# Cross-attention with a character branch on eight cores: last rows and keys-behind-Wq moved in TensorE's opening, constants issued from ScalarE

## The chip, the cores and the metric

One Trainium2 chip, eight cores, one launch. Each core takes four of the 32 batches; the weights are repeated on every core and no core talks to another. The metric is the device time in microseconds of the slowest core. In the tables of the profile PE is TensorE's matmuls, PEld its weight loads, DVE VectorE, ACT ScalarE, POOL GpSimd, SP SyncE; SPq is the time SyncE takes to issue a transfer.

## The reference

Shapes: x is 32x128x320, the context 32x128x192; 8 heads of 40; the last 4 context rows are the "ca" rows.

```python
enc = encoder_hidden_states[:, :end_pos, :]          # 124 rows
ca = encoder_hidden_states[:, end_pos:, :]           # last 4 rows
query = hidden_states @ Wq
hs = _mha(query, enc @ Wk, enc @ Wv)                 # branch A
ca_q1 = jnp.einsum('btc,th->bch', ca, Wq_ca)[:, indices, :]
ca_hs1 = _mha(ca_q1, residual, residual)             # branch B: x is key and value
ca_q2 = ca_hs1 @ Wq
ca_hs2 = _mha(ca_q2, ca @ Wk_ca, ca @ Wv_ca)         # branch C: 4 keys
out = (hs + ca_hs2) @ Wout + b_out + residual
```

## The kernel before

It is written engine by engine: one program each for SyncE, GpSimd, TensorE, ScalarE and VectorE, in an order set by hand, tied by semaphores. A wait that comes early in an engine's program holds back all that stands behind it on that engine.

**Opening (batch 0).** float32 operands are used in two parts. ScalarE rounds a tensor to its high part (`round_x`, `copy(m.wq_h...)`, all shown at the helper's line L793); VectorE or GpSimd subtracts to get the low part. TensorE projects the first queries (`project_first_queries`, L498 to L503): Wq comes in three chunks, each with its own transfer, rounding and subtraction (`wq_l`, L992). Besides the 320 query columns this gives 32 columns that belong to branch B. Those are split into bfloat16 parts (`high_key_parts`, `key_residue`, `middle_key_parts`, `low_key_part`), put beside the queries (`place_key_parts`, written to `q_nat`), transposed (`transpose_queries`, L537), and stacked by VectorE into `m_st` (`stack_keys`, L1025). ScalarE then copies the transposed queries to `qT` (`copy_queries`). `scores_B` (L575) needs `m_st` and `c_st`; the latter is made on VectorE by `stack_queries` from `c_raw`, for batch 0 early, for batches 1 to 3 after the shifts of batch 0 (L1002 to L1009).

**Keys of branch A** (`project_keys`, L526 to L530): for two batches at once, 20 matmuls of 256 columns in two halves. They wait for `wk_l` (VectorE, L1174, after ScalarE's `wk_h` after the transfer of Wk) and for the split context (`c_h`, `c_l`). In the kernel before, half 0 stands behind the query projection, then the transposes, then half 1, then `scores_B`.

**Last rows** (`last_rows`, L548): ca times Wk_ca and ca times Wv_ca, 12 small matmuls each in the trace; VectorE masks them per head into `k2blk` and `v2blk` (`mask_last_rows`, L1040). `keys_behind_wq` (L559, 24 matmuls) multiplies `k2blk` by Wq transposed; ScalarE's `place_g` copies the result, in `b_bank`, to `g`, which `scores_C` (L614) of every batch reads. `values_through_wout` multiplies `v2blk` by Wout.

**Loop over batches.** TensorE's program of batch b holds scores_B, values, (from b = 1) the products of batch b-1, scores_A, the transposed maxima, the next batch's query projection, the shifted scores of B, transposed scores of A, products of B, the next batch's `transpose_queries`, and scores_C. `scores_B` of batch 1 is the second pair of L575.

**Transfers.** All are issued by SyncE in the order of its program: xT of batch 0, three chunks of Wq (176 KB each), cT of batches 0 and 1 (256 KB), Wk (320 KB), the constants, twice `c_raw` (48 KB each, 24 partitions), Wv, caT, Wk_ca, Wv_ca, and the rest.

`WARM_UP` = 8 matmuls of 512 columns on a zeroed tile (L711) precede everything on TensorE.

## Time and profile before

| what | value |
|---|---|
| median of 3 runs | 74.34 us (73.71 to 74.41) |
| the profiled execution's own time | 74.45 us |
| its span, slowest core (core 1) | 72.6 us |
| spans of cores 0 to 7 | 72.4, 72.6, 71.3, 71.5, 71.8, 72.2, 71.9, 71.5 us |
| mean granted clock, cores 0 and 1 / cores 2 to 7 | 0.99 / 0.95 |
| busy share of the span on core 1 | PE 88%, PEld 74%, DVE 70%, ACT 57%, POOL 37% |

The span runs from the first to the last instruction of a core; 1.85 us of the profiled time lie around it. Matmuls overlap in the records, so a "busy" TensorE is not one at its peak: the distance from one start to the next is what a matmul costs in a row. The granted clock of 1.00 is 2.4 GHz and 0.50 is 1.2 GHz.

### The profile page before, as it was taken

To read this page: it belongs to the slowest core of one execution; us is meant where nothing else is said; L and a number is where in the kernel's file an instruction comes from. 1 tells how busy PE (TensorE), PEld (TensorE's weight loads), DVE (VectorE), ACT (ScalarE), POOL (GpSimd) and SP (SyncE) were. 2 spreads that over 40 slices of the span, in tenths; PEclk is the share of its full clock that TensorE was granted. 3 is DMA by queue.
4 is the path that set the end of the run, shared out by engine and by line. 5 is a ranking of instruction groups with operands and counts; after the bars stand their busy time and mean duration, and the time that the engine had idled before them with its cause. 6 is when DMAs were issued, how large, how long until landed. Compare 5 with 4: busy or idle time off the path is not lost.

```text
span 72.6 us, 1731 instructions; the slowest of 8 cores (71.3 to 72.6 us)
## 1 busy us (share of the span) xinstructions
PE 64.2 (88%) x620; PEld 53.6 (74%) x620; DVE 50.8 (70%) x142; ACT 41.2 (57%) x97; POOL 26.9 (37%) x47
## 2 busy tenths in 40 slices
PE   4978636999999999899999999999999998996940
PEld 1325216998899998798977998978997996893720
DVE  3063249375769998409999833999957899799950
ACT  5252448535093858997359973439990477823100
POOL 5995000000647210288490476354066466000000
PEclk9999999999999999999999999999999999999996
DMA  0968999999982000005162002000003000000023
GB/s 5 234 143 260 286 240 241 259 288 295 384 320 78 5 0 0 0 0 179 29 170 86 0 0 99 0 0 0 0 0 98 6 0 0 0 9 0 0 74 107
DMA packets 4608, 7.07 MB, mean 97 GB/s; under 512 B 840, under 2 KB 3016, under 8 KB 4600
## 3 DMA queue, kind: packets, MB, share of 16 engines
q1 hardware_dynamic: 4600, 6.96, 33.4%
q8 instruction: 5, 0.08, 0.5%
q14 instruction: 3, 0.02, 0.2%
HBM read 5.98 MB, written 0.98 MB: 96 GB/s over the span
## 4 chain that ended last, share of the span: by engine, by line
PE 55%; DVE 21%; DMA 10%; issue 4%; SPq 3%; ACT 2%; DVEq 0%
DMA wk<-in_wk 10%; PE s_bank L636 6%; PE r L473 5%; PE t_bank L645 4%; PE r L537 4%; DVE maxA L1047 4%; PE a_bank L661 4%; PE b_bank L614 3%; PE r L474 3%; PE b_bank L606 3%; DVE shift L1080 3%; PE a_bank L548 2%; PE s_bank L575 2%; SPq L340 2%; PE r L476 2%
## 5 line engine op out<-in xcount | busy, mean ns | idle before, releaser
L445 POOL TENSOR_TENSOR p_lo<-pA,p_hi 124x512 f16<-124x512 f32 x6 | 7.0, 1165 | 11.6 <-ACT p_hi L856 10.6
L1047 DVE TENSOR_REDUCE maxB<-s_bank 128x4 f32<-128x512 f32 x8 | 5.3, 679 | 2.2 <-PE s_bank L575 2.1
L419 POOL TENSOR_TENSOR x_l<-xT,x_h 128x256 fp32r<-128x256 f32 x3 | 2.2, 732 | 11.8 <-ACT x_h L793 11.6
L1047 DVE TENSOR_REDUCE maxA<-s_bank 128x4 f32<-128x496 f32 x8 | 5.3, 664 | 1.0 <-PE s_bank L636 1.0
L636 PE MATMUL s_bank<-kT,qT 64*128 64x124 f32 x64 | 5.7, 284 | 0.0
L848 ACT ACTIVATE pB<-t_bank 128x512 f32<-128x512 f32 x8 | 4.3, 592 | 2.0 <-PE t_bank L593 2.0
L1080 DVE TENSOR_TENSOR shift<-s_bank,maxA 128x496 f32<-128x496 f32 x8 | 5.4, 670 | 0.0
L645 PE MATMUL t_bank<-ident,shift 128*124 128x128 f32 x32 | 4.9, 276 | 0.3 <-DVE shift L1080 0.3
L636 PEld LDWEIGHTS s_bank<-kT,qT 64*128 64x128 f32 x64 | 4.8, 187 | 0.3 <-issue 0.2
L1025 DVE SCALAR_TENSOR_TENSOR m_st<-r,const 128x512 bf16<-128x512 f32 x4 | 3.0, 751 | 2.9 <-PE r L537 2.8
L853 ACT ACTIVATE pA<-t_bank 124x512 f32<-124x512 f32 x8 | 4.7, 592 | 0.3 <-PE t_bank L645 0.3
L856 ACT ACTIVATE p_hi<-t_bank 124x512 f16<-124x512 f32 x8 | 4.8, 597 | 0.0
L432 POOL TENSOR_TENSOR v_lo<-v_res,v_mid 124x320 bf16<-124x320 f32 x4 | 3.1, 772 | 3.9 <-ACT v_mid L793 3.9
L711 PE MATMUL s_bank<-warm 128*128 128x512 bf16 x8 | 3.6, 631 | 1.0 <-DVE warm L974 1.0
L429 POOL TENSOR_TENSOR v_res<-v_nat,v_hi 124x320 f32<-124x320 f32 x4 | 3.1, 769 | 3.7 <-ACT v_nat L793 3.6
L661 PE MATMUL a_bank<-v_hi,p_hi 124*128 124x41 bf16 x32 | 4.4, 182 | 0.0
L606 PE MATMUL b_bank<-pB,x 128*64 128x128 f32 x64 | 4.4, 278 | 0.0
L661 PE MATMUL a_bank<-v_mid,p_lo 124*128 124x41 bf16 x32 | 4.4, 181 | 0.0
L661 PE MATMUL a_bank<-v_hi,p_lo 124*128 124x41 bf16 x32 | 4.4, 180 | 0.0
L661 PE MATMUL a_bank<-v_lo,p_hi 124*128 124x41 bf16 x32 | 4.4, 180 | 0.0
L661 PE MATMUL a_bank<-v_mid,p_hi 124*128 124x41 bf16 x32 | 4.4, 180 | 0.0
L645 PEld LDWEIGHTS t_bank<-ident,shift 128*124 128x124 f32 x32 | 3.6, 139 | 0.6 <-DVE shift L1080 0.5
(192 smaller groups left out, 214.7 us busy)
## 6 DMA issues: line engine op xcount, KB each, us to landing
x<-in_x SPq DMA_DIRECT2D x4, 256.0 KB, 9.6
xT<-in_xT SPq DMA_DIRECT2D x4, 192.0 KB, 8.3
out<-y SPq DMA_DIRECT2D x4, 160.0 KB, 1.9
wq<-in_wq SPq DMA_DIRECT2D x3, 176.0 KB, 4.3
cT<-in_cT SPq DMA_DIRECT2D x2, 256.0 KB, 7.8
wqT<-in_wqT SPq DMA_DIRECT2D x1, 512.0 KB, 7.2
wout<-in_wout SPq DMA_DIRECT2D x1, 480.0 KB, 9.4
vw<-vw_parts SPq DMA_DIRECT2D x3, 160.0 KB, 3.1
```

The source lines that it names most:

```text
L445: g.tensor_tensor(m.p_lo[0:SE, u, :, :], m.pA[0:SE, u, :, :], m.p_hi[0:SE, u, :, :], ALU.subtract).then_inc(s.p_split, 1)
L473: mm(dst, act_h(k), w_h[:, k, :], start=(k == 0), stop=False)
L606: last = mm(m.b_bank[slot_rows(u), ch * S:(ch + 1) * S], m.x[:, b, 2 * ch + u, :], m.pB[:, u, ch, :], start=True, stop=True)
L636: last = mm(m.s_bank[u][:, ch * SE:(ch + 1) * SE], m.qT[slot_rows(u), b % 2, ch, :], m.kT[slot_rows(u), b // 2, ch, at:at + SE], start=Tru ...
L645: last = nc.tensor.transpose(m.t_bank[u][0:SE, ch * S:(ch + 1) * S], m.shift[:, u, ch, :], m.ident[:, :])
L661: last = mm(m.a_bank[:, h * (D + 1):(h + 1) * (D + 1)], p[0:SE, u, ch, :], val[0:SE, b % 2, h, :], start=(n == 0), stop=(n == len(pairs) - 1))
L711: mm(m.s_bank[0][:, :], m.warm[:, :], m.warm[:, 0:1].to_broadcast([128, 512]), start=True, stop=True)
L848: nc.scalar.activation(m.pB[:, u, :, :], blocks(m.t_bank[u], S, PAIRS), ACT.Exp).then_inc(s.expB_made, 1)
L853: nc.scalar.activation(m.pA[0:SE, u, :, :], blocks(m.t_bank[u], SE, PAIRS), ACT.Exp).then_inc(s.expA_made, 1)
L856: nc.scalar.activation(m.p_hi[0:SE, u, :, :], blocks(m.t_bank[u], SE, PAIRS), ACT.Exp).then_inc(s.p_hi_made, 1)
L1047: v.tensor_reduce(dst, scores, AX.X, ALU.max).then_inc(sem, 1)
L1080: v.tensor_tensor(m.shift[:, u, :, :], scores_of_A(u), over(m.maxA[:, u, :], SE), ALU.subtract).then_inc(s.shifted, 1)
```

## The change

- SyncE's list is reordered: caT, Wk_ca and Wv_ca come directly behind Wq, then cT, Wk, then Wq transposed, Wv, xT and cT of later batches, x. The constants, `last_mask` and the two `c_raw` transfers are issued by ScalarE instead, ahead of its table load; the `c_raw` ones wait for VectorE's memset of `c_raw`.
- TensorE: 18 warm-up matmuls of 256 columns instead of 8 of 512; 3 and 4 more ahead of the second and third chunk of Wq. Both `last_rows` go around `transpose_queries`, both halves of `project_keys` behind `scores_B` of batch 0, and `keys_behind_wq` behind them, ahead of the values. `transpose_maxima(0)` now waits for `g_placed`.
- ScalarE: the chain of the query parts up to `copy_queries(0)` stands directly behind Wq's rounding, ahead of `wk_h`; the rounding of the context goes to VectorE (a copy of 128x512); `place_g` goes ahead of `copy_values(0)`; the rounding of Wout and v2 goes behind the exponentials of batch 0.
- VectorE: `stack_queries` for batch 0 stands between the second and the third `wq_l`. That for batches 1 to 3 goes to GpSimd as six operations (`stack_later_queries`), as do the split of the context and of Wv.

```diff
-WARM_UP = 8
+WARM_UP, WARM_COLS = 18, 256
+WARM_BEFORE_CHUNK = (3, 4)
 # SyncE
+            sp.dma_start(m.caT[:], caT).then_inc(s.ca_loaded, 16)
+            sp.dma_start(m.wkca[:], wkca).then_inc(s.ca_loaded, 16)
+            sp.dma_start(m.wvca[:], wvca).then_inc(s.wvca_loaded, 16)
             sp.dma_start(m.cT[:, 0, :, :], cT[0]).then_inc(s.cT_loaded[0], 16)
             sp.dma_start(m.wk[:, :, :], wk).then_inc(s.wk_loaded, 16)
-            sp.dma_start(m.const[:, :], const).then_inc(s.const_loaded, 16)
-            sp.wait_ge(s.c_zeroed, 1)
...
 # ScalarE
+            act.dma_start(m.const[:, :], const).then_inc(s.const_loaded, 16)
+            at = HEAD_MASK + (NX - 1) * HEADS
+            act.dma_start(m.last_mask[SLOT:128, :], const[0:SLOT, at:at + HEADS]).then_inc(s.last_mask_loaded, 16)
+            act.wait_ge(s.c_zeroed, 1)
+            for slot in range(2):
+                at = SLOT * slot + D
+                act.dma_start(m.c_raw[at:at + NM * T, :, :], c_rows).then_inc(s.c_loaded, 16)
             act.wait_ge(s.p3_zeroed, 1)
             nc.scalar.activation(m.p3[:, 0:1], m.p3[:, 0:1], ACT.Exp).then_inc(s.table_loaded, 1)
...
-            round_context(0)
+            high_key_parts(0)
+            middle_key_parts(0)
+            copy_q(0)
+            place_key_parts(0)
+            copy_queries(0)
             act.wait_ge(s.wk_loaded, 16)
...
             copy_keys(0, 0, m.t_bank[0])
-            copy_queries(0)
+            round_x(1)
             copy_keys(0, 1, m.t_bank[1])
-            round_x(1)
             round_context(1)
-            act.wait_ge(s.wout_loaded, 16)
-            copy(m.wout_h[:, 0:NX - 1, :], m.wout[:, 0:NX - 1, :], s.wout_rounded)
-            copy(m.wout_h[:, NX - 1, :], m.wout[:, NX - 1, :], s.wout_rounded)
+            place_g()
...
+                exp_B(b, 0)
+                exp_B(b, 1)
+                if b == 0:
+                    act.wait_ge(s.wout_loaded, 16)
+                    copy(m.wout_h[:, 0:NX - 1, :], m.wout[:, 0:NX - 1, :], s.wout_rounded)
+                    copy(m.wout_h[:, NX - 1, :], m.wout[:, NX - 1, :], s.wout_rounded)
                     round_v2()
 # TensorE, batch 0
                 scores_B(b)
                 if b == 0:
-                    last_rows(0, m.wkca, m.a_bank)
+                    pe.wait_ge(s.wk_zeroed, 4)
+                    pe.wait_ge(s.wk_split, 2)
+                    project_keys(0, 0, m.t_bank[0])
+                    pe.wait_ge(s.wk_split, 4)
+                    project_keys(0, 1, m.t_bank[1])
+                    keys_behind_wq()
                 project_values(b)
...
 # GpSimd, new
+            def stack_later_queries():
+                span = slice(1, B)
+                pool.wait_ge(s.c_loaded, 32)
+                pool.wait_ge(s.const_loaded, 16)
+                g.tensor_copy(m.c_hi[:, span, :], m.c_raw[:, span, :]).then_inc(s.c_later, 1)
+                pool.wait_ge(s.c_later, 1)
+                g.tensor_scalar(m.c_res[:, span, :], m.c_hi[:, span, :], m.const[:, RES_SIGN:RES_SIGN + 1], None,
+                                ALU.mult).then_inc(s.c_later, 1)
+                pool.wait_ge(s.c_later, 2)
+                g.tensor_tensor(m.c_res[:, span, :], m.c_res[:, span, :], m.c_raw[:, span, :], ALU.add
+                                ).then_inc(s.c_later, 1)
...
+            stack_later_queries()
+            split_context(0)
+            split_value_weights()
             split_x(1)
 # VectorE
+            stack_first_queries()
+            low_part(m.wq, m.wq_h, m.wq_l, NX, s.wq_rounded, s.wq_split, SCALE, range(NX - 1, NX))
+            key_residue(0)
+            low_key_part(0)
+            dve.wait_ge(s.cT_loaded[0], 16)
+            v.tensor_copy(m.c_h[:, 0, :, :], m.cT[:, 0, :, :]).then_inc(s.c_rounded, 1)
+            stack_keys(0)
             low_key_weights(0)
```

How the order moves, in the rows of the two programs. TensorE before, from the end of the query projection on (`wk` rows are keys, `q_nat` the transposes, `caT` the last rows; x6 counts the program's matmuls):

```order
L503 MATMUL r<-wq_l,x_h 128x352 [waits wq_split]
L526 MATMUL t_bank<-c_h,wk_h 128x256 [waits c_low,c_split,wk_split,wk_zeroed]
L527 MATMUL t_bank<-c_h,wk_l 128x256
...
L537 MATMUL r<-ident,q_nat 128x128 [waits q_copied,m_placed,ident_made,wk_split]
L537 MATMUL r<-ident,q_nat 128x128 x3
L526 MATMUL t_bank<-c_h,wk_h 128x256 [waits c_split,c_low]
...
L575 MATMUL s_bank<-m_st,c_st 128x512 [waits c_stacked,m_stacked,ones_made,ident_bf_made]
L575 MATMUL s_bank<-m_st,c_st 128x512
L548 MATMUL a_bank<-caT,wkca 128x16 [waits ca_loaded]
```

The same place of the changed program:

```order
L535 MATMUL r<-wq_l,x_h 128x352 [waits wq_split]
L581 MATMUL a_bank<-caT,wkca 128x16 [waits ca_loaded]
L581 MATMUL a_bank<-caT,wkca 128x16 x5
L569 MATMUL r<-ident,q_nat 128x128 [waits m_placed,q_copied,ident_made]
L569 MATMUL r<-ident,q_nat 128x128 x3
L581 MATMUL r<-caT,wvca 128x16 [waits wvca_loaded,ca_loaded]
L581 MATMUL r<-caT,wvca 128x16 x5
L607 MATMUL s_bank<-m_st,c_st 128x512 [waits c_stacked,m_stacked,ones_made,ident_bf_made]
L607 MATMUL s_bank<-m_st,c_st 128x512
L558 MATMUL t_bank<-c_h,wk_h 128x256 [waits c_low,c_split,wk_split,wk_zeroed]
```

The keys now stand behind both last rows, the transposes and the first scores. VectorE before, from the low parts of Wq on:

```order
L992 SCALAR_TENSOR_TENSOR wq_l<-wq,wq_h 128x352 [waits wq_rounded] x2
L992 SCALAR_TENSOR_TENSOR wq_l<-wq,wq_h 64x352 [waits wq_rounded]
L1165 TENSOR_TENSOR c_l<-cT,c_h 128x256 [waits c_rounded]
L1168 TENSOR_TENSOR c_h<-cT,c_h 64x256
L1174 SCALAR_TENSOR_TENSOR wk_l<-wk,wk_h 128x4x40 [waits wk_rounded]
L1174 SCALAR_TENSOR_TENSOR wk_l<-wk,wk_h 64x4x40
L1014 TENSOR_TENSOR m_res<-r,m_parts 128x32 [waits m_hi_made]
```

And in the changed program:

```order
L1024 SCALAR_TENSOR_TENSOR wq_l<-wq,wq_h 128x352 [waits wq_rounded] x2
L1034 CAST c_hi<-c_raw 128x128 [waits const_loaded,c_loaded]
L1036 SCALAR_TENSOR_TENSOR c_res<-c_hi,const,c_raw 128x128 [waits c_step]
L1039 CAST c_mid<-c_res 128x128 [waits c_step]
L1041 SCALAR_TENSOR_TENSOR c_st<-c_mid,const,c_res 128x128 [waits c_step]
L1024 SCALAR_TENSOR_TENSOR wq_l<-wq,wq_h 64x352 [waits wq_rounded]
L1046 TENSOR_TENSOR m_res<-r,m_parts 128x32 [waits m_hi_made]
```

The four operations of the first stack have moved in front of the third low part of Wq, on which the query projection ends.

## Rows read from the trace of the kernel before

**Rows 1.** Chain that ended last, core 1: start us, us, engine or transfer, tile, line.
```profile
2.58 0.43 SPq L341
...
3.05 7.29 DMA wk<-in_wk
...
12.50 0.21 PE t_bank L529
...
14.00 0.85 PE r L537 x4
...
32.53 0.32 PE s_bank L575 x2
...
43.61 0.11 PE r L529
```
**Rows 2.** Timeline of TensorE, core 1: start us, busy us, instruction, [idle before it, releaser].
```profile
1.00 3.60 PE L711 MATMUL s_bank<-warm 128*128 128x512 bf16 x8 [1.00 <-DVE warm L974]
...
11.53 0.55 PE L526 MATMUL t_bank<-c_h,wk_h 128*128 128x256 f32 x1 [1.88 <-DVE wk_l L1174]
...
20.54 1.46 PE L548 MATMUL r<-caT,wvca 96*128 96x16 f32 x12
...
24.97 0.41 PE L473 MATMUL r<-wq_h,x_h 128*128 128x352 f32 x1
...
29.45 0.63 PE L537 MATMUL r<-ident,q_nat 128*128 128x128 f32 x4 [0.28 <-ACT q_nat L793]
```
**Rows 3.** Busy us (instructions) per stretch on core 3; behind POOL the granted clock.
```profile
4.90:8.30 3.40, 1.97 (x7) 1.05 (x7) 1.15 (x3) 1.30 (x3) 1.49 (x3) 1.00 0.90 239
8.30:11.70 3.40, 1.87 (x5) 1.22 (x6) 2.65 (x10) 2.27 (x7) 0.00 (x0) 0.50 0.97 261
...
63.80:67.20 3.40, 2.63 (x22) 1.87 (x18) 3.17 (x13) 0.72 (x2) 0.00 (x0) 1.00 0.00 0
```
**Rows 4.** Timeline of ScalarE, core 1.
```profile
0.74 1.28 ACT L861 ACT_TABLE_LOAD   x1 [0.74 <-PEq L1369]
...
11.11 0.23 ACT L793 ACTIVATE m_parts<-r 128x96 bf16<-128x96 f32 x1
...
12.15 0.36 ACT L793 ACTIVATE q_nat<-m_parts 128x192 f32<-128x192 bf16 x1
...
15.67 0.60 ACT L793 ACTIVATE qT<-r 128x512 f32<-128x512 f32 x1 [1.04 <-DVE m_st L1025]
...
20.61 1.08 ACT L793 ACTIVATE wout_h<-wout 128x640 fp32r<-128x640 f32 x2
...
24.73 1.06 ACT L848 ACTIVATE pB<-t_bank 128x512 f32<-128x512 f32 x2
```
**Rows 5.** Timeline of ScalarE, core 0, where two chunks of Wq land together.
```profile
7.21 1.03 ACT L793 ACTIVATE wq_h<-wq 128x352 fp32r<-128x352 f32 x2 [2.40 <-DMA wq<-in_wq]
```
**Rows 6.** Timeline of VectorE, core 1.
```profile
6.50 0.53 DVE L992 SCALAR_TENSOR_TENSOR wq_l<-wq,wq_h 128x352 fp32r<-128x352 f32 x1 [1.03 <-ACT wq_h L793]
8.42 0.52 DVE L992 SCALAR_TENSOR_TENSOR wq_l<-wq,wq_h 64x352 fp32r<-64x352 f32 x1 [1.40 <-ACT wq_h L793]
...
24.95 0.95 DVE L1007 CAST c_mid<-c_res 128x384 bf16<-128x384 f32 x1
...
59.61 0.77 DVE L1133 TENSOR_TENSOR sh<-s,max 128x32 f32<-128x32 f32 x1
```
**Rows 7.** Timeline of GpSimd, core 1.
```profile
1.54 0.29 POOL L388 CAST ident_bf<-ident 128x128 bf16<-128x128 f32 x1
...
6.09 0.36 POOL L451 MEMSET wout_l<- 64x320 f32 x1
...
24.90 0.78 POOL L432 TENSOR_TENSOR v_lo<-v_res,v_mid 124x320 bf16<-124x320 f32 x1 [1.64 <-ACT v_mid L793]
...
59.46 1.68 POOL L439 TENSOR_TENSOR xb<-x,bias 128x320 f32<-128x320 f32 x2
```
**Rows 8.** The page's transfer rate in 40 slices of 1.8 us, core 1.
```profile
GB/s 5 234 143 260 286 240 241 259 288 295 384 320 78 5 0 0 0 0 179 29 170 86 0 0 99 0 0 0 0 0 98 6 0 0 0 9 0 0 74 107
```

More of the change, by code:

```diff
@@ L424, in split_x, with split_value_weights @@
                 pool.wait_ge(s.x_split, b + 1)
+            def stack_later_queries():
[9 more added lines that the diff above has]
+                                ).then_inc(s.c_later, 1)
+                pool.wait_ge(s.c_later, 3)
+                g.tensor_copy(m.c_mid[:, span, :], m.c_res[:, span, :]).then_inc(s.c_later, 1)
+                pool.wait_ge(s.c_later, 4)
+                g.tensor_scalar(m.c_st[:, span, :], m.c_mid[:, span, :], m.const[:, LOW_SIGN:LOW_SIGN + 1], None,
+                                ALU.mult).then_inc(s.c_later, 1)
+                pool.wait_ge(s.c_later, 5)
+                g.tensor_tensor(m.c_st[:, span, :], m.c_st[:, span, :], m.c_res[:, span, :], ALU.add
+                                ).then_inc(s.c_later_stacked, 1)
+                pool.wait_ge(s.c_later_stacked, 1)
+            def split_value_weights():
+                for k, (rows, chunks) in enumerate(((slice(0, 128), slice(0, NC - 1)), (slice(0, SLOT), slice(NC - 1, NC)))):
+                    pool.wait_ge(s.wv_rounded, k + 1)
+                    g.tensor_tensor(m.wv_l[rows, chunks, :], m.wv[rows, chunks, :], m.wv_h[rows, chunks, :], ALU.subtract
+                                    ).then_inc(s.wv_split, 1)
             def split_values(b):
@@ L468, in _, with keep_warm @@
             mm = nc.tensor.matmul
+            def keep_warm(n):
+                for _ in range(n):
+                    mm(m.s_bank[0][:, 0:WARM_COLS], m.warm[:, :], m.warm[:, 0:1].to_broadcast([128, WARM_COLS]),
+                       start=True, stop=True)
             def split_chain(dst, act_h, act_l, w_h, w_l, n, chunks):
@@ L843, in copy_queries, with place_g @@
                 copy(m.qT[:, b % 2, :, :], blocks(m.r0, 128, PAIRS), s.qT_copied)
+            def place_g():
+                act.wait_ge(s.g_made, 1)
+                act.wait_ge(s.g_zeroed, 1)
+                for u in range(2):
+                    copy(m.g[slot_rows(u), :, :, u, 0:HT].rearrange("p b c n -> p c b n"),
+                         m.b_bank[slot_rows(u), :].rearrange("p (c b n) -> p c b n", c=PAIRS, b=B),
+                         s.g_placed, scale=SCALE)
             def exp_B(b, u):
@@ L910, in round_v2 @@
                 copy(m.v2_h[:, :, :], m.v2blk[:, :, :], s.v2_rounded)
-            def place_g():
-                act.wait_ge(s.g_made, 1)
-                act.wait_ge(s.g_zeroed, 1)
-                for u in range(2):
-                    copy(m.g[slot_rows(u), :, :, u, 0:HT].rearrange("p b c n -> p c b n"),
-                         m.b_bank[slot_rows(u), :].rearrange("p (c b n) -> p c b n", c=PAIRS, b=B),
-                         s.g_placed, scale=SCALE)
             for b in range(B - 1):
@@ L993, in low_part, with stack_first_queries @@
                                            ALU.mult, ALU.subtract).then_inc(split, 1)
-            low_part(m.wq, m.wq_h, m.wq_l, NX, s.wq_rounded, s.wq_split, SCALE, range(NX))
-            def stack_queries(n):
-                span, at = c_span[n], 3 * n
+            low_part(m.wq, m.wq_h, m.wq_l, NX, s.wq_rounded, s.wq_split, SCALE, range(NX - 1))
+            def stack_first_queries():
+                span = slice(0, 1)
                 dve.wait_ge(s.c_loaded, 32)
```

112 lines of the change are left out of this document (39 added, 73 removed).

## The prediction

> **What bounds the kernel now.** I read three views first: the chain of waits, TensorE's timeline, and the windows with the granted clock. The chain says that the first 11.5 us belong to transfers: the last one it follows is Wk, issued at 3.05 and landed at 10.34, and the keys start at 11.53 [rows 1, 2]. From there to the second pair of scores_B at 32.53 the reader sees TensorE on nearly every row of its timeline; its idle time in that stretch is the 0.28 us ahead of the transposes at 29.45 [rows 2]. So the opening is bound by what lets the keys start, and the 21.0 us from 11.53 to 32.53 by TensorE's own work. Behind 32.53 the change moves no instruction, and I carry that part over as it is: the time changes by what the scores_B of batch 1 moves.
>
> The clock is the third view. A key matmul of 256 columns costs 0.21 us of distance at the start and 0.11 late in the kernel [rows 1]: 1.2 and 2.4 GHz. Core 3 shows it in the granted clock: 1.00 in 4.9:8.3, with TensorE busy 1.97 of 3.40 us, then 0.50; in 63.8:67.2, busy 2.63, it stays at 1.00 [rows 3]. Core 1, the slowest, ran its warm-up of eight times 512 columns in 3.60 us, the 1.2 GHz level [rows 2].
>
> **What the change adds up to.** Call E the end of the third `wq_l` on VectorE, with which the query projection can finish; before it is 8.42 + 0.52 = 8.94 [rows 6]. All is built on core 1.
>
> *From E to the keys.* In the new order the keys hang behind the whole query chain, since ScalarE copies the queries ahead of rounding Wk. Step by step: the last matmul 0.5 (an estimate: 352 columns at 1.2 GHz are 0.29, and about as long until its end releases ScalarE); the key parts from the first copy to the last, 11.11 to 12.51, 1.40; transposes 0.63 at the high clock [rows 2]; from the end of the transposes (14.85 [rows 1]) to the copy at 15.67 0.82, which holds `m_st`; the copy 0.60 [rows 4]; from a landed Wk to the first key matmul 11.53 - 10.34 = 1.19; hops 0.1. Sum 5.2: the keys start at E + 5.2 instead of 11.53. Wk itself is no longer in front. It lands behind 12 + 240 + 240 KB more from SyncE and 115 KB from ScalarE, 607 KB or 0.62 MB; at 240 to 286 GB/s [rows 8] that is 2.2 to 2.6 us, so near 12.8, and it is wanted at E + 4.0.
>
> *What leaves TensorE's path behind the keys.* Transposes 0.85, the first scores 0.32 (as the second pair) and two last rows of 1.46 [rows 1, 2]: 4.1 us now run ahead of the keys, inside waits. The cover is real only while the chain's waits are longer than the work; the last rows stand ahead of the transposes, and their 1.46 fits in the 1.40 of key parts with 0.1 over.
>
> *The clock.* The longer warm-up (4,608 columns at 1.2 GHz, 3.84 us, ending at 4.84) and seven fillers put 0.8 to 1.6 us of work into the gaps in which core 3 fell from 1.00. If the clock stays high, 20 key matmuls save 0.1 each: 2.0 us. If not, nothing.
>
> *What comes instead.* For batch 1's transposes ScalarE must exponentiate (1.06), round Wout (1.08, until now done at 20.61) and v2 (0.5, by the rounding of a similar size [rows 5]), and make the key parts. Before, it began the exponentials at 24.73 and had the parts ready for 29.45: 4.7 us with the two copies of g in them [rows 2, 4]. New work of 1.6 replaces those copies and some idle time, so it stays near 4.5, while TensorE has only 3.7 us of work between the shifted scores and the transposes, because keys_behind_wq no longer stands there (24.97 to 29.17 is 4.2 [rows 2]; about three query matmuls of it, 0.5, now run earlier). That leaves 0.8 us idle, and up to 1.6 if GpSimd's v_lo (0.78 [rows 7]) holds up VectorE's part of that chain. I take 1.2 instead of 0.28: +0.9.
>
> Sum: the second scores_B comes at E + 5.2 + 21.0 - 4.1 - 2.0 + 0.9 = E + 21.0, and the time changes by E + 21.0 - 32.53 = **E - 11.5**. Everything hangs on E.
>
> *E without interference.* The 115 KB from ScalarE now travel among the chunks of Wq: 0.12 MB at about 250 GB/s, +0.45. So E would be 9.4 and the gain 2.1. ScalarE issues its four transfers (0.43 each by SyncE's [rows 1]) ahead of the table load of 1.28 [rows 4]; its first rounding comes about 0.5 later, near 4.1, and the first chunk of Wq is rounded by about 5.1. The second chunk's rounding ended at 6.50 before [rows 6], so this is covered; with slots twice as long (+1.7) it would cost some 0.3.
>
> The Trainium skill ("DMA: Bandwidth & Descriptors", section "Issuing engines are not separate DMA queues") says that transfers from several engines run on the same 16 DMA engines and interleave, and that only issue time is saved. By it the 0.45 is due in full; only SyncE issues here before, so no row shows it.
>
> *E with GpSimd beside it.* GpSimd is free at 6.45 [rows 7] and then runs six operations of 384 columns. A two-input one of 320 columns takes 0.78 [rows 7], so 0.93; a one-input one of 128 takes 0.29 [rows 7], so between 0.29 and 0.87, say 0.65. Together 4.5 us, from 6.5 to about 11.5, exactly where VectorE wants the second `wq_l`, the four stack operations and the third `wq_l`. What such company costs is in the trace: the cast c_mid starts at 24.95, beside v_lo (24.90 to 25.68), and ends at 25.90, 0.22 after it; the subtraction sh, 32 columns, takes 0.77 from 59.61 and ends at 60.38, just behind the first of two GpSimd additions of 0.84 [rows 6, 7]. VectorE stood still until GpSimd's operation was over, once with one input and once with two. So each VectorE operation that comes while GpSimd works waits for its end. On core 1: second `wq_l` 6.50 to 7.03, GpSimd's cast until about 7.7, then c_hi and c_res together until 8.1, GpSimd until 8.75, c_mid and c_st until 9.2, then either the third `wq_l` at once (E = 9.7) or after a 0.93 addition (E = 10.6). On core 0 the second chunk lands only at 7.21 [rows 5], and the same play starts a microsecond later: E near 11. The slowest core counts; I take E = 10.5, a change of -1.0. Ends: 9.4 (no meeting) and 13.0 (all of the remaining 4.5 us of GpSimd and VectorE's own 1.6 in a row from 7.0).
>
> The own time of the profiled execution is 74.45 (span 72.6 plus 1.85), 0.1 above the median of 74.34. Forecast: 74.45 - 1.0 = 73.4.
>
> **Rivals.**
>
> 1. *Full gain.* VectorE's short operations slip through between GpSimd's, or `c_raw` lands so that they do not meet; the clock is high. For it: GpSimd needs a wait between any two of its own. Against: both start on the same transfers. E = 9.4: 74.45 - 2.1 = 72.3.
> 2. *Slower: VectorE waits behind every one of GpSimd's operations.* Place: the six operations from 6.5 on. It decides from E above 11.5. At E = 12 to 13, +0.5 to +1.5; and TensorE, idle for three microseconds ahead, would run the last rows at the low clock, where 1.46 could be 2.9 and push the transposes by up to 1.4. Price taken +1.3: 75.7. The Trainium skill has it so ("SBUF — State Buffer", section "SBUF: two separate sides"): the port pair is an exclusive lock held for a whole instruction, against VectorE operations in a 2-port mode or with two SBUF inputs. The two rows above agree with it (0.95 and 0.77).
> 3. *The clock is lost in the waits.* Last rows are small matmuls with gaps around them, and core 3 fell with more than half of a stretch busy [rows 3]. Then the keys run at 0.21: 73.4 + 2.0 = 75.4. Against: core 3 kept it near the end at 2.63 of 3.40 busy, and the fillers bring the opening near that.
> 4. *It does not do what it says.* The chunks of Wq land a microsecond late behind ScalarE's transfers (`c_raw` goes to few partitions), E becomes about 11.3, and the work moved into waits only pays for the later start: 74.2.
>
> **How the numbers follow.** Forecast with E from 9.9 to 11.1: 0.38, its own range 72.9 to 74.1. Rival 1: 0.17; rival 2: 0.20; rival 3: 0.15; rival 4: 0.10. One per cent, 0.74 us, is about what a measurement of this kernel can tell from no change. Faster (below 73.6) takes 0.23 of the forecast, 0.17 of rival 1 and 0.02 of rival 3 (cores that keep the clock for part of the keys): 0.42. Same takes 0.15, 0.05 of rival 3 and 0.10 of rival 4: 0.30. Slower is the rest, 0.28. The range reaches from just below rival 1, 71.9, to just below rival 2, 75.6.
>
> **What would show it.** In the new profile: the third `wq_l` ends between 9.9 and 11.1, with VectorE rows of 0.35 stretched to 0.7 or more where a GpSimd row lies beside them (a short one there refutes the collision); the keys start 5.2 us behind it, on `wk_l`, not on Wk's transfer; key matmuls 0.11 apart (0.21 means rival 3); about 1.2 us idle ahead of batch 1's transposes, released by ScalarE; scores_B of batch 1 near 31.5. Wrong would be the whole sum if TensorE were found waiting for something not in it, `g_placed` at the maxima or Wq transposed at keys_behind_wq, or if the part behind scores_B of batch 1 did not keep its length.

## The result and the profile after

| | before | changed |
|---|---|---|
| median of the runs | 74.38 us (73.71 to 74.45, 4 runs) | 80.25 us (79.83 to 80.47, 4 runs) |
| ratio | | 1.079, 95% interval 1.067 to 1.091 |
| span of the slowest core in the profiled execution | 72.6 us | 78.5 us (core 0) |
| spans of its eight cores | 71.3 to 72.6 | 74.0 to 78.5 |

Slower by 5.9 us, where 1.0 less was forecast, and outside the range. Here and below a ratio is taken over the undisturbed executions alone (neither group of four cores over 1% longer than the other at a lower clock, and the time within 1.5% of the kernel's fastest), while the medians in us are over all executions. The page of the changed kernel, core 0: its first line, the clock in 40 slices of 2 us, and the row of Wq's transfers (the last number is the median from issue to landing).

```profile
span 78.5 us, 1768 instructions; the slowest of 8 cores (74.0 to 78.5 us)
...
PEclk9999555555556999999999999999999999999999
...
wq<-in_wq SPq DMA_DIRECT2D x3, 176.0 KB, 6.6
```

The row PEclk has the clock at its lower level, 1.2 GHz, from 8 to 24 us. TensorE's timeline on core 0 has the whole loss in ten rows; its counterparts of before are in [rows 2].

```profile
0.98 3.87 PE L497 MATMUL s_bank<-warm 128*128 128x256 bf16 x18 [0.98 <-DVE warm L1006]
...
12.66 0.66 PE L535 MATMUL r<-wq_l,x_h 128*128 128x352 f32 x1 [1.30 <-DVE wq_l L1024]
13.12 2.58 PE L581 MATMUL a_bank<-caT,wkca 96*128 96x16 f32 x12
15.54 1.09 PE L569 MATMUL r<-ident,q_nat 128*128 128x128 f32 x4
16.42 2.58 PE L581 MATMUL r<-caT,wvca 96*128 96x16 f32 x12
18.94 0.61 PE L607 MATMUL s_bank<-m_st,c_st 64*128 64x512 bf16 x2
19.48 0.58 PE L558 MATMUL t_bank<-c_h,wk_h 128*128 128x256 f32 x1
...
23.91 3.39 PE L591 MATMUL b_bank<-k2blk,wqT 128*128 128x128 f32 x24
...
35.32 0.63 PE L569 MATMUL r<-ident,q_nat 128*128 128x128 f32 x4 [1.14 <-ACT q_nat L822]
...
38.33 0.39 PE L607 MATMUL s_bank<-m_st,c_st 64*128 64x512 bf16 x2
```

VectorE and GpSimd on the same core, where E, the end of the third `wq_l`, is made (before: [rows 6, 7]):

```profile
8.79 0.68 DVE L1024 SCALAR_TENSOR_TENSOR wq_l<-wq,wq_h 128x352 fp32r<-128x352 f32 x1 [2.48 <-ACT wq_h L822]
9.39 0.45 DVE L1034 CAST c_hi<-c_raw 128x128 bf16<-128x128 f32 x1
9.88 1.11 DVE L1036 SCALAR_TENSOR_TENSOR c_res<-c_hi,const,c_raw 128x128 f32<-128x128 bf16 x1
11.02 0.47 DVE L1039 CAST c_mid<-c_res 128x128 bf16<-128x128 f32 x1
11.52 0.35 DVE L1041 SCALAR_TENSOR_TENSOR c_st<-c_mid,const,c_res 128x128 bf16<-128x128 bf16 x1
11.79 0.82 DVE L1024 SCALAR_TENSOR_TENSOR wq_l<-wq,wq_h 64x352 fp32r<-64x352 f32 x1
```
```profile
7.91 0.50 POOL L425 CAST c_hi<-c_raw 128x384 bf16<-128x384 f32 x1 [1.23 <-issue]
8.51 1.25 POOL L427 TENSOR_SCALAR c_res<-c_hi,const 128x384 f32<-128x384 bf16 x1
9.84 0.99 POOL L430 TENSOR_TENSOR c_res<-c_res,c_raw 128x384 f32<-128x384 f32 x1
10.90 0.50 POOL L433 CAST c_mid<-c_res 128x384 bf16<-128x384 f32 x1
11.51 1.40 POOL L435 TENSOR_SCALAR c_st<-c_mid,const 128x384 bf16<-128x384 bf16 x1
```

E is 12.61, against 8.79 on this core before. `c_res` on VectorE began with GpSimd's addition (9.84 to 10.83) and ended 0.16 behind it; `c_mid` (11.02 to 11.49) ended 0.09 behind GpSimd's cast.

The forecast was E + 21.0 for the second scores_B, with E = 10.5: 31.5. They came at 38.33, 6.8 later, and the span is 78.5 where 71.6 was forecast. The 6.8 divide so: E 2.1; from E to the keys 6.87 instead of 5.2, 1.7; from the keys to the second scores_B 18.85 instead of 15.8, 3.05. Behind them nothing moved: 72.6 - 32.46 = 40.1 before, 78.5 - 38.33 = 40.2 after.

On every other core the same three terms can be read. Where E was early (cores 1, 5, 6: 9.2 to 9.9) the span is 74.0 to 74.2; where it was late (cores 0, 2, 4: 12.3 to 12.9), 77.6 to 78.5. Core 1, on which the whole sum was built, has E = 9.88, which its own part of the working allowed (9.7 or 10.6), and still its second scores_B came at 34.00, 24.1 behind E and not 21.0: its keys lay 0.21 apart. So a late E is not all of the loss.

### The profile page after: what moved, and what is told of

It reads as the page before. It is cut to its first block, busy times and chain, and to the rows that moved or that the text cites. A ratio compares the mean times of both kernels' runs of the same rounds, so it can differ in the third digit from the quotient of the medians.

```text
span 78.5 us, 1768 instructions; the slowest of 8 cores (74.0 to 78.5 us)
## 1 busy us (share of the span) xinstructions
PE 68.3 (87%) x637; PEld 58.5 (74%) x637; DVE 49.1 (63%) x135; ACT 40.2 (51%) x96; POOL 35.8 (46%) x57
## 4 chain that ended last, share of the span: by engine, by line
PE 51%; DVE 20%; ACT 12%; DMA 8%; issue 4%; SPq 1%
DMA wq<-in_wq 8%; PE b_bank L591 4%; PE r L503 4%; PE t_bank L679 3%; PE r L581 3%; PE a_bank L581 3%; PE s_bank L670 3%; PE r L569 3%; PE b_bank L640 3%; PE r L504 2%; PE b_bank L648 2%; ACT p_hi L894 2%; PE a_bank L695 2%; DVE maxA L1079 2%; DVE shift L1112 2%
## 5 line engine op out<-in xcount | busy, mean ns | idle before, releaser
L497 PE MATMUL s_bank<-warm 128*128 128x256 bf16 x25 | 5.5, 396 | 1.0 <-DVE warm L1006 1.0
L1101 DVE TENSOR_TENSOR c_full<-b_bank,c_st 128x128 bf16<-128x128 f32 x4 | 1.1, 286 | 7.2 <-PE b_bank L616 7.2
L497 PEld LDWEIGHTS s_bank<-warm 128*128 128x128 bf16 x25 | 3.2, 141 | 2.4 <-DVE warm L1006 1.0
```

Of the source, the lines that this page charges most:

```text
L497: mm(m.s_bank[0][:, 0:WARM_COLS], m.warm[:, :], m.warm[:, 0:1].to_broadcast([128, WARM_COLS]), start=True, stop=True)
```

## The experiments

My theory after the result: three causes, GpSimd beside VectorE (E late), the clock (last rows and transposes at 1.2 GHz on the way to the keys, then the keys at 0.21), and ScalarE's transfers (chunks of Wq late). The rival was that the order itself loses, with the keys behind the whole query chain. The time is that of the slowest of eight cores, so one core that lost its clock sets a run. I therefore also give the middle core, the median span over all cores and executions of a kernel: 72.0 before (71.8 to 72.2 in the groups of runs below), 76.7 changed (75.0 to 76.9 in its four executions taken one by one).

**1. GpSimd waits.** The changed kernel, in which GpSimd's six operations wait for the third `wq_l`:

```diff
+            pool.wait_ge(s.wq_split, NX)
             stack_later_queries()
             split_context(0)
```


> The changed kernel, but GpSimd starts its six stack operations only when the third wq_l is made. Theory A (collision, then clock): E, the end of the third wq_l, which was 9.2 to 12.9 over the cores, falls to what the chunks of Wq allow, 9.2 to 10.3; with it the slowest span falls from 78.5 to 76 or less, the time from 80.25 to 77 to 78. Theory B (the transfers from ScalarE alone make the chunks late and so set E): E stays above 11 on four cores and the time within 1% of 80.25.

79.07 us, ratio 1.059 (1.051 to 1.066), middle core 76.2; 77 to 78 was expected. E fell to 9.0 to 10.9: the collision is real. But the keys came at 17 to 18.6, 8 us behind E. Core 2, TensorE, then GpSimd:

```profile
18.63 0.55 PE L559 MATMUL t_bank<-c_h,wk_h 128*128 128x256 f32 x1 [0.83 <-POOL c_h L409]
```
```profile
10.98 0.50 POOL L425 CAST c_hi<-c_raw 128x384 bf16<-128x384 f32 x1 [4.32 <-DVE wq_l L1025]
...
17.76 0.72 POOL L409 TENSOR_TENSOR c_h<-cT,c_h 64x256 fp32r<-64x256 f32 x1
```

The wait only handed the delay on: the split of the context, which the keys need, stands behind the six operations on GpSimd.

**2. Longer fillers.** 8 and 6 warm-up matmuls ahead of the second and third chunk instead of 3 and 4, and more in the later waits:

```diff
-WARM_BEFORE_CHUNK = (3, 4)
+WARM_BEFORE_CHUNK = (8, 6)
...
+                    if k == NX - 1:
+                        keep_warm(10)
...
             project_first_queries()
+            keep_warm(3)
...
+                    keep_warm(8, m.b_bank)
                     pe.wait_ge(s.wk_zeroed, 4)
```


> The changed kernel with more fillers on the zeroed tile: 8 and 6 ahead of chunks two and three, 10 ahead of the wait for the third wq_l, 3 ahead of the transposes, 8 ahead of the keys. The GpSimd operations stay where they are. Theory A: the clock stays high on most cores, last rows cost 1.5 instead of 2.6 and a key matmul 0.11 instead of 0.21, so 2 to 3 us off: 77 to 78. If the clock is not the second half of the loss (theory C: the loss is all of it the later E), the fillers change nothing or cost up to 0.5: 80 to 81.

78.59 us, ratio 1.056 (1.047 to 1.065), middle core 73.2: 3.5 less than the changed kernel. Most cores ran their keys 0.115 apart, and E stayed late on the cores that GpSimd holds up (12.77 on core 0, 12.31 on core 4, the slowest). The fillers have a price of their own: on core 1 E was 9.75, but the last matmul of the projection stood behind ten fillers until 11.62, and the keys came 7.4 behind E. Over the cores it was 5.6 to 7.4.

**3. Both.** The edits of 1 and 2 together.

> Both edits together. Theory A: both causes gone, E 9.2 to 10.3 and the high clock from about 5 us on: 74.0 to 75.0, about the kernel before. If only one of the causes is real, it gives what that edit alone gives, 77 to 78.

78.81 us, ratio 1.050 (1.037 to 1.063), middle core 75.2; the 74.0 to 75.0 expected were missed. E at 8.9 to 9.7 and the keys at 16.8 to 18.0: the split of the context again.

**4. ScalarE's issues alone.** The kernel before, with const, last_mask and c_raw issued by ScalarE ahead of its table load and nothing else changed:

```diff
+            act.dma_start(m.const[:, :], const).then_inc(s.const_loaded, 16)
...
+                act.dma_start(m.c_raw[at:at + NM * T, :, :], c_rows).then_inc(s.c_loaded, 16)
             act.wait_ge(s.p3_zeroed, 1)
```


> The kernel before with one part of the change: the constants, last_mask and both c_raw transfers issued by ScalarE ahead of its table load, all else in SyncE's old order. Theory A says that this alone delays the second and third chunk of Wq by 0.4 to 1.2 us (they landed at 7.1 and 7.7 before, 8.3 and 9.2 in the changed kernel on the slowest cores), which Wk's transfer still covers here: within 1% of before, 74.0 to 75.0. Theory B (the transfers are the main loss): the keys start 1 us or more later and the time is 75.5 or more.

75.91 us, ratio 1.015 (1.007 to 1.024), middle core 72.9, 1.0 more than before: theory B's side, where I had expected Wk's transfer to cover it. ScalarE on core 1:

```profile
1.76 1.17 ACTq L859 DMA_DIRECT2D c_raw<-in_c_rows  x2
2.96 1.28 ACT L861 ACT_TABLE_LOAD   x1 [2.96 <-issue]
...
4.49 0.52 ACT L786 ACTIVATE x_h<-xT 128x384 fp32r<-128x384 f32 x1
...
11.96 0.83 ACT L786 ACTIVATE wk_h<-wk 128x320 fp32r<-128x320 f32 x2 [1.43 <-DMA wk<-in_wk]
```

The table load starts at 2.96 instead of 0.74 [rows 4]. Wk landed at about 11.9, 1.6 behind the 10.34 of [rows 1]. Over the eight cores Wk, issued at 3.1 in both kernels, took 7.3 to 8.9 us to land instead of 6.5 to 7.3: 0.4 to 2.2 later, 1.1 in the mean. The 115 KB that now travel ahead of it, and stood behind it before, are 0.45 us by the rate of the page. E came 0.5 later in the mean (9.1 against 8.6), which is the 0.45 that I had charged.

**5. GpSimd's six operations behind its splits.** 

```diff
-            stack_later_queries()
             split_context(0)
             split_value_weights()
             split_x(1)
+            stack_later_queries()
```


> The changed kernel with GpSimd's six operations for the stack of batches 1 to 3 moved behind its splits of the context, of Wv and of x of batch 1, so that GpSimd is idle while VectorE works on the query chain, and the split of the context waits for nothing of GpSimd's own. If the later start of the keys is the collision between GpSimd and VectorE (theory): the third wq_l ends at 9.2 to 10.4 on every core instead of up to 12.9, c_res on VectorE is back at 0.35 us, the keys start 5.8 to 6.9 us behind it, so at 15.5 to 17.0, the clock is still lost (keys 0.21 apart at the start), and the time is about 76.5 us, a ratio near 1.03. If the transfers of Wq from the opening are what is late (rival): E stays above 11 on the slow cores and the time near 79 to 80. A second rival: the six operations now meet VectorE's later work and give the gain back behind the keys; then the keys start early but the second scores_B stay above 36.

78.87 us, ratio 1.057 (1.048 to 1.066), middle core 75.4. E at 9.0 to 10.1, keys at 14.2 to 17.0, clock low: E and keys as the first theory has them, but a time 2.4 us above its 76.5. The profiled execution (77.73) is 1.2 above it, the others more; in the profiled one seven cores also wait 0.2 to 1.4 us for GpSimd at the second key projection, behind the six operations that now stand there.

**6. The same with moderate fillers** (6 and 5 ahead of the chunks, 4 ahead of the last matmul of the projection, 3 behind it, 6 ahead of the keys).

> The kernel with GpSimd's later stack moved behind, plus more matmuls of the warm-up kind in TensorE's waits: 6 and 5 ahead of the second and third chunk of Wq, 4 ahead of the last matmul of the query projection, 3 behind it, 6 ahead of the keys. Theory (the rest of the loss is the clock, low through last rows, transposes and the first keys): last rows take 1.46 instead of 2.58 us, the keys start at 15.2 to 16 and lie 0.115 apart, the second scores_B come 16.3 us behind them at about 32, and the time is 73.8 to 74.5 us, a ratio of 0.99 to 1.00: the change without its two defects is worth nothing or little. Rival (the order itself costs, since the whole chain of the queries stands ahead of the keys): the clock is high and the time is still above 75.5.

78.58 us, with 75.83 to 81.19 from run to run, so that no ratio can be given; middle core 73.7. Expected were 73.8 to 74.5; the rival, over 75.5 at a high clock, has the numbers. In the profiled execution five cores are at full clock; core 5 of it, TensorE:

```profile
11.00 1.41 PE L583 MATMUL a_bank<-caT,wkca 96*128 96x16 f32 x12
...
15.48 0.36 PE L560 MATMUL t_bank<-c_h,wk_h 128*128 128x256 f32 x1
...
27.30 0.36 PE L560 MATMUL r<-c_h,wk_h 128*128 128x256 f32 x1 [1.85 <-POOL c_h L409]
```

E is 10.33 here, and the keys start 5.15 behind it, as the sum has it. A new wait of 1.85 us stands at 27.30: GpSimd's six operations now lie in front of the second context's split. On core 2, where this wait is 2.82 us, the granted clock fell behind it from 1.00 to 0.69.

**7. The six operations back on VectorE, four of them, behind the masks of the last rows, with the fillers of 6.**

```diff
+                    stack_later_queries()
                 fill_queries(b)
```


> The changed kernel with both of its suspected defects out: the later stack is back on VectorE (four operations, behind the masks of the last rows, where VectorE idled 2.5 us in the run with the stack behind the splits), and the same additional fillers keep TensorE's clock. The order and the transfers of the change stay. Theory (collision and clock are the whole loss, the order itself is neutral): third wq_l at 9 to 10.8, keys 5.2 us behind it where the clock holds, so at 14.2 to 16, 0.115 apart, no wait of 1.85 us for the second context's split at the second key projection, second scores_B 16.3 us behind the keys at 30.5 to 32.3, time 73.2 to 74.5, a ratio of 0.98 to 1.00. Rival (the clock can't be held through last rows and transposes in every run, whatever fills the waits): the ratio stays at 1.02 or more, and cores that lose the clock start their keys 6 us and more behind the third wq_l.

Ratio 1.001 (0.995 to 1.007), middle core 72.0, that of before. But this ratio rests on three of twelve executions. In the other nine the loss sits on one to four single cores, which took 73.5 to 79.3 us, while the rest took 70.6 to 73.1. The median of all twelve is 76.38, 2.2% above the 74.72 of before, whose 23 executions all lie between 74.16 and 75.43. So the middle core is back, and the slowest core, which is the metric, mostly is not. That is the rival's side of the expectation. Core 2, with the clock at full from the warm-up on:

```profile
14.34 0.35 PE L538 MATMUL t_bank<-c_h,wk_h 128*128 128x256 f32 x1
...
27.63 0.63 PE L549 MATMUL r<-ident,q_nat 128*128 128x128 f32 x4 [1.11 <-ACT q_nat L804]
...
30.64 0.39 PE L587 MATMUL s_bank<-m_st,c_st 64*128 64x512 bf16 x2
```

E is 9.20, so keys at E + 5.14 and 1.11 idle ahead of the transposes, as in the sum; second scores_B 16.3 behind the keys, 0.5 more than its 15.8; and a span of 70.7 on this core. On core 7 the second chunk was rounded only at 8.85, TensorE idled 1.03 us, and the keys started at 18.11, the first half of them 0.21 apart (span 75.4).

**8. VectorE's stack alone.** As 7 with the change's own warm-up.

> The changed kernel with only the later stack taken from GpSimd and given back to VectorE (four operations behind the masks of the last rows); the warm-up, the orders and the transfers are those of the change. Theory (the two losses are separate and about add up: fillers alone took the ratio from 1.079 to 1.056, both together to 1.00): the third wq_l ends at 9 to 10.8 on every core, the clock is lost in the waits, the keys start 5.8 to 6.9 us behind it at 0.21 us apart, and the ratio is 1.02 to 1.04. Rival (they only bite together: with the query chain on time the change's own fillers hold the clock): ratio 1.00 to 1.01.

78.02 us beside 74.16 before in the same runs (too uneven for an interval; the quotient of the medians is 1.052), middle core 74.5. VectorE, core 1, whose second chunk was rounded at 8.26, as on core 0 of the changed kernel:

```profile
8.79 0.53 DVE L1002 SCALAR_TENSOR_TENSOR wq_l<-wq,wq_h 128x352 fp32r<-128x352 f32 x1 [2.44 <-ACT wq_h L800]
...
9.49 0.35 DVE L1014 SCALAR_TENSOR_TENSOR c_res<-c_hi,const,c_raw 128x128 f32<-128x128 bf16 x1
...
10.41 0.51 DVE L1002 SCALAR_TENSOR_TENSOR wq_l<-wq,wq_h 64x352 fp32r<-64x352 f32 x1
```

E is 10.92 without GpSimd beside it, 12.61 with it: the collision costs 1.7 us from the same start. The ratio of the medians is above the 1.02 to 1.04 expected; on none of the cores did the keys keep the high clock throughout, though E was 8.8 to 11.1. The middle cores make a table of four:

| middle core, us | the change's fillers | more fillers |
|---|---|---|
| stack on GpSimd | 76.7 | 73.2 |
| stack on VectorE | 74.5 | 72.0 |

The fillers at the lower right are those of run 6, at the upper right the somewhat more of run 2. Before is 72.0. The fillers give 3.5 or 2.5, the stack 2.2 or 1.2. The two together are the whole loss of the middle core, 4.7 us, and roughly they add up: each is there without the other.

**9. Constants by SyncE, with 6.** Directly behind Wq's chunks, and VectorE's first stack behind the third `wq_l`.

> As the kernel with the later stack moved behind and the additional fillers, but the constants and the two loads of c_raw are issued by SyncE directly behind the chunks of Wq, none by ScalarE, and VectorE makes the first stack behind the third wq_l instead of ahead of it. Theory (ScalarE's four issues delay x_h by 0.9 us and their transfers delay the chunks of Wq by about 1 us): x_h is rounded near 3.5, the third wq_l ends at 8.4 to 9.2, the keys start about 1 us earlier than in the kernel with ScalarE's issues, and the time is 0.8 to 1.2 us lower. Rival: c_raw now lands so late, or the stack stands so long in front of the key residue on VectorE, that the keys start no earlier: the times agree within 0.4 us.

78.47 us, ratio 1.035 (1.025 to 1.044), middle core 75.0, which is worse than 6, where 0.8 to 1.2 less was expected. E fell to 7.3 to 9.0 as expected, but the keys stayed at 14.7 to 18.2. TensorE, core 3:

```profile
11.10 2.23 PE L590 MATMUL a_bank<-caT,wkca 96*128 96x16 f32 x12 [1.39 <-DMA wkca<-in_wkca]
```

The last rows now waited for their transfer, the transposes behind them, and the clock fell.

**10. Constants by SyncE, with 7,** behind Wk's rows for the last rows, and the first stack behind the low key part.

> The changed kernel with the later stack on VectorE and the additional fillers, and the constants and c_raw issued by SyncE behind Wk's rows for the last rows (none by ScalarE), with the first stack on VectorE behind the low key part. Theory (ScalarE's issues cost about 1 us of the query chain's start, here as in the kernel before): third wq_l at 7.3 to 9, the first last rows may still wait for their transfer, which ends near 10.5 to 11; the keys start near 13.5 to 14.5 instead of 14.3 to 16.1, and the ratio is 0.98 to 0.99. Rival (behind the query chain the next transfer, Wk's rows for the last rows, is what the chain waits for, and the gap costs the clock): no gain over the kernel with ScalarE's issues, 1.00 or more.

74.95 us, ratio 1.016 (1.008 to 1.023), middle core 71.8; the rival was right. E 7.6 to 8.7, keys at 13.9 to 14.8, 5.8 to 6.6 behind it. VectorE, core 1, directly in front of `m_st` (12.03):

```profile
11.69 0.43 DVE L1215 CAST c_h<-cT 128x512 fp32r<-128x512 f32 x1 [0.73 <-DMA cT<-in_cT]
```

The transposes were over at about 11; VectorE, in order, stood for the context's transfer, which only the keys need. An E that is 1 to 2 us earlier brings little here: the next transfer holds the chain.

**11. The last rows behind the projected keys,** with 5.

```diff
-            last_rows(0, m.wkca, m.a_bank)
             pe.wait_ge(s.ident_made, 1)
             transpose_queries(0)
-            last_rows(1, m.wvca, m.r1)
...
                     project_keys(0, 1, m.t_bank[1])
+                    last_rows(0, m.wkca, m.a_bank)
+                    last_rows(1, m.wvca, m.r1)
                     keys_behind_wq()
```


> The changed kernel with the later stack behind GpSimd's splits, and both last rows moved from ahead of and behind the transposes to directly behind the projected keys. No additional fillers, so the clock is low in the waits. Theory (at the low clock the last rows of 2.58 us each are no filling of a wait but a delay on the way to the keys): the transposes follow the key parts at once, the keys start 5.0 to 5.6 us behind the third wq_l instead of 5.8 to 6.9, and the second scores_B come 1.5 to 2.5 us further behind the keys than there, since the last rows now stand in TensorE's work: the time is 0 to 1.5 us above that kernel's 77.7 to 79.3. Rival (the last rows are hidden in the waits): keys as far behind the third wq_l as in that kernel, and the time 2.9 us longer.

82.71 us, ratio 1.104 (1.094 to 1.113), middle core 78.8, 3.4 above 5. Core 5, TensorE:

```profile
15.82 0.55 PE L558 MATMUL t_bank<-c_h,wk_h 128*128 128x256 f32 x1 [0.92 <-DVE wk_l L1200]
...
20.23 2.58 PE L581 MATMUL a_bank<-caT,wkca 96*128 96x16 f32 x12
22.64 2.72 PE L581 MATMUL r<-caT,wvca 96*128 96x16 f32 x12
```

The keys start at E + 5.83 instead of up to 6.87, so last rows at the low clock do delay the keys by 1.0. Yet out of the waits they cost 5.0 of TensorE's own time here, at the low clock once more. The time is 3.8 above that of run 5, where I had expected 1.5 at most and the rival 2.9: in this order, last rows in the waits are the part that pays.

**12. The change's warm-up alone on the kernel before,** 18 times 256 columns and 3 and 4 fillers.

> The kernel before with only the warm-up of the change as it is: 18 matmuls of 256 columns, 3 and 4 ahead of the second and third chunk of Wq. Theory (three and four fillers are too few to keep the clock through the waits for transfers): the first keys lie 0.21 apart on most cores, and the time is within 0.7% of before. Rival (they are enough, as my sum has it): keys 0.115 apart, and the ratio 0.98 to 0.99, as with the longer fillers.

74.54 us, ratio 0.999 (0.994 to 1.003), middle core 71.6. On seven of the eight cores all or part of the keys lie 0.21 apart: too few fillers.

**13. The warm-up with 8 and 6 fillers and 12 more ahead of the keys' wait, on the kernel before.**

```diff
+WARM_BEFORE_CHUNK = (8, 6)
...
             project_first_queries()
+            keep_warm(12)
```


> The kernel before with only the warm-up side of the change, and more of it: 18 matmuls of 256 columns instead of 8 of 512, 8 and 6 of them ahead of the second and third chunk of Wq, 12 ahead of the keys' wait. All else, orders and transfers, as before. Theory (the clock alone is worth 2 us, as the sum has it): the keys start at 11.0 to 11.5 as before and lie 0.115 apart from the first on, the second scores_B come at about 30, and the time is 72.3 to 72.9 us, a ratio of 0.97 to 0.98. Rival (the clock falls anyway, or the fillers hold up the query projection as much as they save): 0.99 to 1.01.

73.84 us, ratio 0.987 (0.980 to 0.993), middle core 71.3. The keys lie 0.115 apart on all cores. By the mean of the eight cores the second scores_B come 19.6 behind the keys instead of 20.6, 1.0 less and not 2.0, and the keys themselves start 0.5 later, as E is later by that. The time stayed above the 72.3 to 72.9 expected. TensorE on core 1 shows where the rest of the 2 us went:

```profile
15.38 1.51 PE L556 MATMUL a_bank<-caT,wkca 96*128 96x16 f32 x12 [0.71 <-DMA wvca<-in_wvca]
...
25.69 0.62 PE L653 MATMUL t_bank<-ident,shift 128*124 128x128 f32 x4 [0.65 <-ACT pB L856]
...
28.89 0.63 PE L545 MATMUL r<-ident,q_nat 128*128 128x128 f32 x4 [0.37 <-ACT q_nat L801]
```

The two last ones wait for ScalarE, which, in order, had waited for a transfer that is wanted later:

```profile
21.11 0.63 ACT L801 ACTIVATE c_h<-cT 128x512 fp32r<-128x512 f32 x1 [4.69 <-DMA cT<-in_cT]
```

**14. The same, with two loads put right:** the first last rows no longer wait for Wv's rows, and the second context is loaded ahead of Wout and of x.

```diff
-            sp.dma_start(m.x[:, 0, :, :], x[0]).then_inc(s.x_loaded[0], 16)
...
+            sp.dma_start(m.cT[:, 1, :, :], cT[1]).then_inc(s.cT_loaded[1], 16)
             sp.dma_start(m.wout[:, :, :], wout).then_inc(s.wout_loaded, 16)
+            sp.dma_start(m.x[:, 0, :, :], x[0]).then_inc(s.x_loaded[0], 16)
...
-                if n == 0:
-                    pe.wait_ge(s.ca_loaded, 48)
+                pe.wait_ge(s.ca_loaded, 32)
+                if n == 1:
+                    pe.wait_ge(s.wvca_loaded, 16)
```


> The kernel before with the fillers that held the clock (ratio 0.987), and two things for the waits that came up there in place of slow matmuls: the first last rows wait only for the context and Wk's rows of them and not for Wv's (0.71 us idle there), and the second context is loaded ahead of Wout and x of batch 0 (ScalarE stood 4.69 us for it, until 21.1, and its exponentials then left TensorE idle 0.65 us and the transposes of batch 1 0.37). Theory (of the 2.0 us that the clock gives, 1.0 was lost again to these waits): second scores_B near 30.5 instead of 31.3, time 72.8 to 73.3, a ratio near 0.975. Rival: the waits are only passed on to the next transfer, and the ratio stays within 0.4% of 0.987.

**72.63 us (72.32 to 73.08, 6 runs), ratio 0.973 (0.968 to 0.979), middle core 70.2.** This beats both kernels. Second scores_B come 18.7 behind the keys by the mean of the cores, and of the three waits one is left, on core 2:

```profile
27.72 0.63 PE L546 MATMUL r<-ident,q_nat 128*128 128x128 f32 x4 [0.47 <-ACT q_nat L803]
```

## Why the prediction was wrong, point by point

Three terms of E + 21.0 failed, and together they are the 6.8 us on core 0: E itself (2.1), the way from E to the keys (1.7), and the 2.0 us that a high clock was to save on the keys, with 1.05 beside them.

- **"I take E = 10.5".** This term failed first: 12.61 on core 0, the slowest, and 11.1 in the mean of the cores. From the 8.79 of before it grew by three parts. The second chunk of Wq was rounded 1.05 later (8.26 against 7.21, [rows 5]); I had charged 0.45. From that rounding to E it was 2.66 without GpSimd's company (run 8) against 8.79 - 7.21 = 1.58 before, 1.08 more: VectorE's own first stack now stands ahead of the third `wq_l`, and the third chunk came 0.8 behind the second instead of with it. GpSimd's company is 1.69 (runs 1, 5 and 8 take it out). I had assumed GpSimd to start at 6.5 and the chunk at the old 7.21; the six operations started at 7.91, so they met the whole of the stack and the third `wq_l`. With 5.6 us busy in place of the 4.5 estimated, they were longer too: the one-input TENSOR_SCALAR took 1.25 and 1.40, not 0.65.
- **"So each VectorE operation that comes while GpSimd works waits for its end".** The mechanism was right and its form was not. VectorE did stand still behind GpSimd's two-input addition and its casts. Beside TENSOR_SCALAR it mostly did not: the second `wq_l` (8.79 to 9.47) and the third (11.79 to 12.61) ended 0.29 and 0.30 before that operation did, the third stretched from 0.51 to 0.82, and `c_st` took its usual 0.35; only `c_hi` (9.39 to 9.84) ended just behind one. The Trainium skill ("SBUF — State Buffer", section "SBUF: two separate sides") has an exclusive lock for whole instructions. The addition fits that; three of the four rows beside TENSOR_SCALAR do not, and the rows decide.
- **"From E to the keys", 5.2.** Right where the clock holds and no filler stands in front: 5.15 and 5.14 in runs 6 and 7 (on core 4 of run 7, with last rows at 1.41 too, it is 6.8, as the last matmul of the projection stands behind fillers until 10.73 with E at 8.98). In the changed kernel it was 5.8 to 6.9, because last rows (2.58 against 1.41 in run 6) and transposes ran at 1.2 GHz on the way. I named this price in rival 2 alone, for an E above 12; it came on cores with E below 11 as well (core 3: E 10.72, keys at 17.59).
- **"20 key matmuls save 0.1 each: 2.0 us".** They saved nothing on core 0, and on no core did all of them lie 0.11 apart: rival 3 came together with rival 2, and also where E was early (cores 1, 5 and 6). I had judged that fillers of 0.8 to 1.6 us bring the opening near the busy share of a stretch that had kept the clock. Run 12 shows that the change's fillers don't hold it even in the old order; run 2 shows that longer ones mostly do.
- **From the keys to the second scores_B** the rest is 1.05: the two last rows, transposes and first scores are 3.8 by the distances of the rows, not the 4.1 that I took from lengths; keys_behind_wq, now earlier and partly at the low clock, 3.39 instead of 2.94; a wait of 0.21 for `v_nat`; the first key matmul.
- **"+0.9" for ScalarE ahead of batch 1's transposes.** Right: 1.14 idle where 1.2 was said, released by `q_nat`, with VectorE's `v_h` (33.79 to 34.55) beside GpSimd's `v_lo` (33.64 to 34.41).
- **"Behind 32.53 I carry that part over".** Right to 0.1.
- **The rivals** 2, 3 and 4 all came in part, and I had given each its chance and its price alone. The range ended at 75.6, just below rival 2's 75.7; rivals 2 and 3 together, with E at 12.6, give 74.45 + 1.1 + 2.0 + 1.4 = 79.0, 1.4 short of the 80.32 of the profiled execution. The mistake of method is that rivals which do not exclude each other were never added up. That a late E by itself makes TensorE lose its clock is likely on core 0 (idle 1.68 us in front of the second chunk and 1.30 in front of the last matmul of the projection), but it is not shown: on cores with an early E, and in run 8 without the collision, the clock was low as well.
- **"TensorE's own work" as the bound from 11.53 to 32.53** was a misreading. TensorE is busy there, but the chain of waits of the kernel before, on core 1, leaves it at 20.59 and runs through VectorE, with the very stack of batches 1 to 3 in it (24.01 to 26.55), and ScalarE until 29.45:

```profile
20.59 0.66 DVE maxA L1047
...
23.23 0.67 DVE v2blk L1040 x3
...
24.95 0.96 DVE c_mid L1007
...
28.94 0.37 ACT q_nat L793
```

  So when the keys were sped up by 2.0 (run 13), the way to the second scores_B became only 1.0 shorter, as waits of 0.71, 0.65 and 0.37 appeared. What comes nearest to the 72.3 of rival 1 is run 14 (72.63), and it keeps the order of before.

Open stays why four transfers of together 115 KB make Wk 1.1 us late in the mean (run 4); they were not tried one at a time, and not from another engine at the same place. Open also stays why single cores lose 2 to 8 us in most executions of run 7.

## What to carry to other kernels

Before moving an operation to an idle engine, lay its rows beside those of VectorE in the window in which it will run: GpSimd cost the chain 1.7 us there, while VectorE did the same work in four operations inside a later wait. When work is moved into waits, price it at the low clock, and add up the prices of rivals that can come together, with the times of the slowest core. Follow the chain of waits through a stretch in which an engine looks busy before calling it the bound. And try the cheap part alone: enough fillers, one semaphore less in a wait and one load moved forward gave 2.7%, where the reordering with its two defects taken out gave nothing in its quietest executions and lost 2.2% by the median of all.
